# Bias rows in the step product, one convolution tile on TensorE, and one state input of layer 1 multiplied by GpSimd

## The chip, the cores and the metric

The kernel runs on all eight cores of one Trainium2 chip. Each core gets one of eight batch entries and computes alone; no core waits for another. The metric is the device time of the slowest core in microseconds (us), median of the runs. TensorE multiplies matrices, VectorE, ScalarE and GpSimd work on 128 partitions elementwise (ScalarE also evaluates exp, silu and the like), and SyncE issues the DMAs. Here every engine has its own instruction stream, and the streams meet only at semaphores.

## The reference, cut to what matters

Two layers work on x of 512 positions by 256 features per core. Each layer is a normalised and modulated attention replacement (a state-space recurrence) and a feed-forward part. What the change touches is this:

```python
# layer 0, two directions (forward, and backward on a second convolution)
xf, res = split(x @ in_proj_w.T)                 # 512 channels each
xf = silu(causal_dw_conv(xf, conv_w, conv_b))    # 4 taps
delta, B, C = split(xf @ x_proj_w.T)             # 16 rows each
delta = softplus(delta @ dt_proj_w.T + dt_proj_b)
# ... 16 states: exp(-delta*A), delta*u*B_n, scan, times C_n, summed
# layer 1, one direction, 256 channels
h = norm(x) @ w_in.T + b_in
h = silu(norm(conv1d(h, conv_w)))
Delta = softplus((h @ w_d1.T + b_d1) @ w_d2.T + b_d2)
A_bar, BX = exp(-Delta[..., None] * A), (Delta * h)[..., None] * Bm[:, :, None, :]
states = scan(A_bar, BX)                         # 16 states
y = einsum(states, Cm) + D * h
```

Behind layer 1's recurrence stand its output projection, a norm, three routed two-layer perceptrons (q, k, v) and a softmax attention.

## The kernel before, in words

Features lie on partitions and the 512 positions along the free axis. The recurrences are cut into five units of 16 states: units 0 to 3 are layer 0 (forward and backward, each 512 channels in two halves), unit 4 is layer 1. The states are numbered k = 0 to 79 through all units; layer 1 has k = 64 to 79. `GATED` is 64 and `NS` is 16. The order of every engine's work is written out by hand in one function per engine.

For one state k the engines do this. ScalarE makes the decay, exp(-delta*A), by two activations (`decay`, L523), into a slot in SBUF or, for states on GpSimd, into a PSUM bank. The input delta*u*B_k is made in one of three ways. Way one: TensorE broadcasts the row B_k to all partitions into `b_ps` (`broadcast`, L1381) and VectorE multiplies into `state_ps[k % 2]` (`state_input`, L875). Way two: ScalarE scales a transposed delta*u by B_k (`turned_input`, four activations, L545) and TensorE turns it back by eight transposes into the bank (`turned_input`, L1390). Way three: GpSimd multiplies delta*u by a row B_k that a DMA has broadcast (`state_input`, L1213, `load_b`). `on_pool(k)` and `turned(k)` choose the way, and every list of states (`DVE_INPUTS`, `POOL_INPUTS`, `TURNED_INPUTS`, `SBUF_DECAYS`) follows from them. Before, `on_pool` is never true in layer 1; there states 66, 67, 69, 70, 72, 73, 75, 76, 78 and 79 are turned, and 64, 65, 68, 71, 74 and 77 are VectorE's.

VectorE then runs the scan (`scan`, L898). GpSimd multiplies by the row C_k (`part_of_y`, L1223) and TensorE adds the product to `y_ps` by two products with the identity (`add_part`, L1412). The last state of layer 1 is finished by VectorE in `last_part` (L913 to L918).

Ahead of the first recurrence stands the front. TensorE makes four tiles of the input projection (`in_x`, L1462), in two halves of the positions: first half one of all four tiles, then half two of all four. ScalarE copies each tile to `xz` (`take_x`, L605). VectorE runs the four taps of the convolution of each tile (`conv`, L780 and L783), ScalarE applies silu (`scan_input`, L572), and TensorE accumulates the low-rank product `xp0` over the four tiles (`low_rank`, L1345). Two products of the gate, `in_z`, stand ahead of `xp0` in TensorE's order. ScalarE copies `xp0` to `xd` (L579), TensorE makes the step product `dt0` (`step_product`), and the step size follows.

The softplus of the step size is written as max(v, 0) + ln(1 + z) with z = exp(-|v|), and a correction for the rounding of 1 + z. For unit 0 and unit 4 it is done in halves on ScalarE and VectorE (`softplus_halves`, L486 to L490, and `halves`, L826 to L833, then `step_size`, L841 and L844); for units 1 to 3 by `take_step` and GpSimd. The bias of v is added in each of these instructions.

In layer 1's norm (norm 2 in the code) TensorE turns the second half's reciprocal deviations (`deviation(2, 1)`, L1318) behind two products of zeros (`keep_busy`), then sums the weights' columns (`w_sum`, L1587), then makes `w_in` in four pieces (L1596). PSUM banks are given out by the table `PLAN`; a product waits until the last reader of its bank is done.

## Time and profile before

| | us |
|---|---|
| median of 3 runs | 598.43 (598.34 to 599.22) |
| the profiled execution, its own time | 597.52 |
| its span on the slowest core (core 2) | 595.7 |
| spans of cores 0, 1, 3, 4, 5 | 594.7, 594.9, 594.5, 595.3, 594.2 |
| spans of cores 6, 7 | 571.5, 574.4 |
| mean granted clock, cores 0 to 5; 6 and 7 | 0.830 to 0.832; 0.879 and 0.876 |
| busy: TensorE, VectorE, ScalarE, GpSimd | 519.6, 420.7, 351.9, 284.7 |

1.8 us of the profiled execution lie outside the span. Every moment below is counted from the start of the span of the core named, core 2 where none is. A row of the timeline shows the start, the duration, engine, line, operation, out<-in and the count of instructions merged in it. A float32 product of 512 columns stands as two records. The granted clock is TensorE's, as a share of 2.4 GHz: 1.00 is 2.4 GHz and 0.50 is 1.2 GHz.

### The profile page before, as it was taken

Reading aid. Unit: us, or ns where it says so; the run is one execution under the profiler, and the core shown is the slowest. Engines: PE = TensorE matmul, PEld = TensorE weight load, DVE = VectorE, ACT = ScalarE, POOL = GpSimd, SP = SyncE. Lnnn points to the kernel's source line nnn. Section 1 sums busy time; section 2 is a strip of 40 time slices with the busy share of each in tenths; the row PEclk is TensorE's granted clock in tenths of the full one; section 3 lists DMA queues with packets and bytes.
Section 4 is the critical chain, followed back from the end, with each engine's and each line's share of the span. In section 5 each row is a group of like instructions: output and inputs, shape, how many; then the busy total and the mean of one; then the engine's idle time right before and its main releaser. Section 6 shows DMA issues by size and latency. Waiting matters only on the chain. (4 is left out here: it accounts for less than half of the span.)

```text
span 595.7 us, 5184 instructions; the slowest of 8 cores (571.5 to 595.7 us)
## 1 busy us (share of the span) xinstructions
PE 519.6 (87%) x1570; PEld 282.9 (47%) x1576; DVE 420.7 (71%) x504; ACT 351.9 (59%) x605; POOL 284.7 (48%) x142
## 2 busy tenths in 40 slices
PE   8979789977968696677789999995899899999997
PEld 5624235643433253333335887632555574444474
DVE  2479799999999999999998812329897444610442
ACT  4458969657998999969980531337993123400410
POOL 3003759999999999989991000031786000000000
PEclk9858678877878877879889988685688678999999
DMA  8812144426452422456741021002241005603000
GB/s 239 299 46 82 53 110 78 82 73 107 87 105 72 104 90 57 103 99 112 244 147 52 1 69 73 0 2 74 80 93 41 0 4 95 120 0 142 1 0 36
DMA packets 21756, 48.74 MB, mean 82 GB/s; under 512 B 2368, under 2 KB 5744, under 8 KB 20832
## 3 DMA queue, kind: packets, MB, share of 16 engines
q1 hardware_dynamic: 21728, 48.41, 31.8%
q8 instruction: 13, 0.21, 0.1%
q14 instruction: 15, 0.12, 0.1%
HBM read 47.63 MB, written 0.77 MB: 81 GB/s over the span
## 5 line engine op out<-in xcount | busy, mean ns | idle before, releaser
L1223 POOL TENSOR_TENSOR slots<-slots,c_rows 128x1024 f32<-128x1024 f32 x78 | 184.8, 2374 | 55.0 <-DVE slots L903 28.3
L1412 PE MATMUL y_ps<-slots,wts 128*128 128x512 f32 x312 | 173.5, 701 | 3.0 <-POOL slots L1223 3.0
L1412 PEld LDWEIGHTS y_ps<-slots,wts 128*128 128x128 f32 x312 | 66.8, 225 | 73.2 <-issue 65.9
L535 ACT ACTIVATE slots<-tail,half_a 128x512 f32<-128x512 f32 x128 | 83.2, 709 | 13.3 <-DVE tail L858 9.5
L898 DVE TENSOR_TENSOR_SCAN state_ps<-slots,state_ps 128x1024 f32<-128x1024 f32 x37 | 84.8, 2293 | 1.7 <-ACT slots L523 1.1
L903 DVE SCALAR_TENSOR_TENSOR slots<-slots,state_ps 128x1024 f32<-128x1024 f32 x64 | 77.9, 1218 | 1.6
L523 ACT ACTIVATE slots<-dd,neg_a 128x511 f32<-128x511 f32 x106 | 69.6, 709 | 1.3 <-DVE dd L841 1.3
L1213 POOL TENSOR_TENSOR slots<-dd,b_rows 128x1024 f32<-128x1024 f32 x14 | 33.1, 2365 | 36.4 <-DVE dd L844 36.4
L1390 PE MATMUL state_ps<-wts,mlp_a 128*128 128x128 f32 x152 | 24.8, 317 | 25.1 <-DVE slots L903 15.2
L523 ACT ACTIVATE state_ps<-dd,neg_a 128x511 f32<-128x511 f32 x54 | 35.0, 680 | 15.4 <-DVE state_ps L935 15.3
L448 ACT ACTIVATE scratch<-xc 128x256 f32<-128x256 f32 x20 | 7.5, 417 | 59.4 <-DVE xc L756 59.4
L898 DVE TENSOR_TENSOR_SCAN slots<-slots,state_ps 128x1024 f32<-128x1024 f32 x16 | 36.1, 2279 | 4.4 <-ACT slots L523 1.4
L1390 PEld LDWEIGHTS state_ps<-wts,mlp_a 128*128 128x128 f32 x152 | 20.1, 162 | 40.2 <-ACT mlp_a L545 35.9
L1257 POOL TENSOR_TENSOR stat<-stat,cols 128x1 f32<-128x1 f32 x2 | 1.1, 554 | 75.2 <-DVE stat L1095 75.2
L898 DVE TENSOR_TENSOR_SCAN state_ps<-state_ps,xc 128x1024 f32<-128x1024 f32 x13 | 29.8, 2292 | 4.0 <-ACT state_ps L523 4.0
L898 DVE TENSOR_TENSOR_SCAN state_ps<-state_ps,slots 128x1024 f32<-128x1024 f32 x14 | 32.1, 2291 | 0.7 <-ACT state_ps L523 0.7
L545 ACT ACTIVATE mlp_a<-mlp_a,b_t 128x256 f32<-128x256 f32 x76 | 32.1, 495 | 0.0
L1213 POOL TENSOR_TENSOR xc<-dd,b_rows 128x1024 f32<-128x1024 f32 x13 | 30.7, 2363 | 0.3 <-issue 0.2
L875 DVE TENSOR_TENSOR state_ps<-dd,b_ps 128x1024 f32<-128x1024 f32 x24 | 28.9, 1205 | 0.1
L1381 PE MATMUL b_ps<-bc,sel 96*128 96x512 bf16 x24 | 11.2, 468 | 17.9 <-DVE state_ps L875 17.9
L590 ACT ACTIVATE slots<-g_ps,cols 128x512 f32<-128x512 f32 x2 | 1.4, 687 | 30.6 <-PE g_ps L1282 30.6
L545 ACT ACTIVATE tail<-xc,b_t 128x256 f32<-128x256 f32 x40 | 17.0, 498 | 1.6 <-PE state_ps L1390 1.6
(374 smaller groups left out, 851.3 us busy)
## 6 DMA issues: line engine op xcount, KB each, us to landing
c_rows<-rows_dram SPq DMA_DIRECT2D x80, 256.0 KB, 3.6
b_rows<-rows_dram SPq DMA_DIRECT2D x27, 256.0 KB, 5.1
mlp_b<-mlps_in SPq DMA_DIRECT2D x2, 2048.0 KB, 9.5
mlp_a<-mlps_in SPq DMA_DIRECT2D x2, 2048.0 KB, 8.6
wts<-wts_in SPq DMA_DIRECT2D x1, 2080.0 KB, 17.3
wts<-wts_in SPq DMA_DIRECT2D x1, 1344.0 KB, 12.4
mlp_a<-wmod_in SPq DMA_DIRECT2D x2, 512.0 KB, 14.7
mlp_a<-wmod_in SPq DMA_DIRECT2D x1, 1024.0 KB, 20.0
```

The lines of the kernel that those rows point to most:

```text
L448: nc.scalar.activation(sq[:, c, at_half(s)], xc[:, c, at_half(s)], ACT.Square).then_inc(squared, 1)
L523: ins = nc.scalar.activation(dst[:, t, 1:L], dt[:, UNIT_SLOT[unit] + t, 1:L], ACT.Exp, scale=neg_a[:, UNIT_COL[unit] + t, n:n + 1])
L535: ins = nc.scalar.activation(ring_q[:, k % RQ, t], tail[:, UNIT_SLOT[unit] + t], ACT.Tanh, bias=HALF_LOG_1E12, scale=half_a[:, UNIT_COL[un ...
L545: ins = nc.scalar.activation(new_t[unit][i % 2][:, q], dtu_turned_at[unit][:, q], ACT.Copy, scale=b_t[:, UNIT_DIR[unit] % 2, q, n:n + 1])
L875: nc.vector.tensor_tensor(state_ps[k % 2][:], dtu[:, rng(UNIT_SLOT[unit], DH)], b_ps[:].unsqueeze(1).to_broadcast([P, DH, L]), ALU.mult).t ...
L898: nc.vector.tensor_tensor_scan(out, a, new, 0.0, ALU.mult, ALU.add).then_inc(scan_done, 1)
L903: nc.vector.scalar_tensor_tensor(ring_q[:, k % RQ], ring_q[:, k % RQ], 1.0, state_ps[k % 2][:], ALU.add, ALU.mult).then_inc(g_done, 1)
L1213: nc.gpsimd.tensor_tensor(ring_i[i % RI], dtu[:, rng(UNIT_SLOT[unit], DH)], b_rows[:, i % RB].unsqueeze(1).to_broadcast([P, DH, L]), ALU.m ...
L1223: nc.gpsimd.tensor_tensor(ring_q[:, k % RQ], ring_q[:, k % RQ], c_rows[:, k % RC].unsqueeze(1).to_broadcast([P, DH, L]), ALU.mult).then_in ...
L1381: mm(b_ps[:], state_row[:, n:n + 1].to_broadcast([96, P]), bc3[d % 2][0:96], start=True, stop=True).then_inc(b_ready, 1)
L1390: ins = nc.tensor.transpose(state_ps[k % 2][:, t, rng(q * P, P)], new_t[k // NS][i % 2][:, q, rng(t * P, P)], ident)
L1412: ins = mm(y_ps[t][:], ident, part[:, ::-1] if backward else part, start=False, stop=last, skip_group_check=True)
```

## The change

First, the bias of the step products becomes a 17th row: the weights of `dt`, `dt_b` and `d2` get the bias as a row, `xd` gets a row of ones (the activation that writes it has a column `dt_one` as its bias, or the constant in `bcd_b`), and the activations and VectorE's instructions on v lose their bias operand. In `halves` VectorE's max and the subtraction of the correction become one instruction that reads PSUM, and ln and the sum that follows are cut into two halves.

Second, tile 2 of the first convolution (`TILE_ON_PE`) is made by TensorE with four diagonal matrices (`x_diag`, made by GpSimd), and ScalarE's silu reads it from PSUM. `in_x` is made tile by tile and no longer half by half.

Third, in layer 1's norm the two products of zeros are dropped, the first piece of `w_in` stands ahead of `deviation(2, 1)`, and `w_sum` behind it, in another bank.

Fourth, state 66 is on GpSimd: its row of B is loaded ahead of layer 1's rows of C, GpSimd multiplies it ahead of its first part of y, ScalarE writes its decay to PSUM, and its turned input is gone from ScalarE and TensorE. State 69 and all later ones keep their way.

```diff
 def on_pool(k):
-    return 2 <= k < GATED and k % 2 == 0 and (...)
+    return k == GATED + 2 or 2 <= k < GATED and k % 2 == 0 and (...)
 def turned(k):
     if k >= GATED:
-        return k >= GATED + 2 and (k - GATED) % 3 != 1
+        return k > GATED + 2 and (k - GATED) % 3 != 1
...
+            ("conv_x", 1, ["s1b"], lambda j: (u_ready, TILE_ON_PE + 1)),
-            ("w_sum", 1, ["y0"], lambda j: (w_summed, 1)),
+            ("w_sum", 1, ["s0b"], lambda j: (w_summed, 1)),
...
             store_rows(2)
+            load_b(GATED + 2)
             for k in range(GATED, UN):
                 load_c(k)
...
-                act.wait_ge(half_exp, done + DH)
-                nc.scalar.activation(l, z, ACT.Ln, bias=col("one")).then_inc(sp_ln, 1)
+                for j in range(DH):
+                    act.wait_ge(half_exp, done + j + 1)
+                    nc.scalar.activation(l[:, j], z[:, j], ACT.Ln, bias=col("one")).then_inc(half_ln, 1)
...
-            for j in range(DT - 1):
+            for j in range(DT):
                 take_x(j)
             scan_input(0, 0)
-            take_x(DT - 1)
+            scan_input(0, 1)
+            scan_input(0, 2)
             take_z(0)
-            scan_input(0, 1)
+            scan_input(0, 3)
             take_z(1)
-            scan_input(0, 2)
-            scan_input(0, 3)
...
                 for j in range(DH):
-                    dve.wait_ge(half_abs, done + j + 1)
-                    nc.vector.tensor_scalar(dt[:, j], tile(name, j), col(bias, j), 0.0, ALU.add, ALU.max).then_inc(v_ready, 1)
                     dve.wait_ge(half_exp, done + j + 1)
...
-                    dve.wait_ge(v_ready, step * DH + j + 1)
-                    ins = nc.vector.tensor_tensor(dt[:, j], dt[:, j], w[:, j], ALU.subtract)
-                ins.then_inc(sp_less, 1)
+                    nc.vector.scalar_tensor_tensor(dt[:, j], tile(name, j), 0.0, w[:, j], ALU.max, ALU.subtract).then_inc(v_ready, 1)
...
-            for t in range(DT):
+            for i, t in enumerate(t for t in range(DT) if t != TILE_ON_PE):
                 dve.wait_ge(xz_ready, t + 1)
-                conv(t)
+                conv(i, t)
...
             deviation(1)
+            state_input(GATED + 2)
             for k in range(GATED, UN):
...
-            for s in range(2):
-                for j in range(DT):
-                    bank_free("in_x", j)
+            for j in range(DT):
+                bank_free("in_x", j)
+                for s in range(2):
...
+            product("conv_x", 0, [(x_diag[:, k], xz[:, TILE_ON_PE, k:k + L]) for k in range(TAPS)])
             for j in range(2):
                 in_z(j)
             low_rank(0)
...
             variance(2, 1)
-            keep_busy(SPARE[2], 2)
-            deviation(2, 1)
...
             w_in_half(0, 0)
+            deviation(2, 1)
...
```

TensorE's order in the front, where `y_ps0`, `y_ps1`, `b_ps` and `state_ps1` are the banks of the four tiles of `in_x` and the products on `h` into `state_ps0` are the first two of `in_z`. Before:

```order
L1462 MATMUL y_ps0<-h,wts 128x256 x2
L1462 MATMUL y_ps1<-h,wts 128x256 x2
L1462 MATMUL b_ps<-h,wts 128x256 x2
L1462 MATMUL state_ps1<-h,wts 128x256 x2
...
L1282 MATMUL state_ps0<-h,wts 128x512 x4
L1345 MATMUL y_ps0<-u,wts 80x512 x4
```

And after:

```order
L1482 MATMUL y_ps0<-h,wts 128x256 x4
L1482 MATMUL y_ps1<-h,wts 128x256 x4
L1482 MATMUL b_ps<-h,wts 128x256 x4
L1482 MATMUL state_ps1<-h,wts 128x256 x4
L1302 MATMUL state_ps1<-xz,scratch 128x512 x4
L1302 MATMUL state_ps0<-h,wts 128x512 x4
L1365 MATMUL y_ps0<-u,wts 80x512 x4
```

The four products on `xz` are new and stand ahead of `in_z` and of `xp0` (the products on `u`).

VectorE's order in layer 1's step size, from the splitting of the rows to the first scan. `dd` holds the step size, `slots` z and ln(1 + z), `scratch` the correction. Before:

```order
L826 TENSOR_SCALAR dd<-g_ps,cols 128x512
L828 TENSOR_SCALAR scratch<-slots 128x512
L830 TENSOR_TENSOR scratch<-scratch,slots 128x512
L833 TENSOR_TENSOR dd<-dd,scratch 128x512
L826 TENSOR_SCALAR dd<-state_ps,cols 128x512
L828 TENSOR_SCALAR scratch<-slots 128x512
L830 TENSOR_TENSOR scratch<-scratch,slots 128x512
L833 TENSOR_TENSOR dd<-dd,scratch 128x512
L841 TENSOR_TENSOR dd<-dd,slots 128x1024
L844 TENSOR_TENSOR dd<-dd,u 128x1024
```

And after:

```order
L844 TENSOR_SCALAR scratch<-slots 128x512
L846 TENSOR_TENSOR scratch<-scratch,slots 128x512
L848 SCALAR_TENSOR_TENSOR dd<-g_ps,scratch 128x512
L844 TENSOR_SCALAR scratch<-slots 128x512
L846 TENSOR_TENSOR scratch<-scratch,slots 128x512
L848 SCALAR_TENSOR_TENSOR dd<-state_ps,scratch 128x512
L856 TENSOR_TENSOR dd<-dd,slots 128x512 x2
L860 TENSOR_TENSOR dd<-dd,u 128x1024
```

Four instructions of 512 columns have become two, and the sum is in two halves. Layer 0's front has the same rows.

ScalarE's order at the start of layer 1's recurrence, where `xc<-state_ps1` is the copy of the turned delta*u, a group on `neg_a` is a decay (two activations a state) and `tail<-xc,b_t` a turned input. Before:

```order
L523 ACTIVATE slots<-dd,neg_a 128x511 x2
L710 ACTIVATE xc<-state_ps1 128x1024
L523 ACTIVATE slots<-dd,neg_a 128x511 x2
L545 ACTIVATE tail<-xc,b_t 128x256 x4
L523 ACTIVATE slots<-dd,neg_a 128x511 x2
L545 ACTIVATE tail<-xc,b_t 128x256 x4
L523 ACTIVATE slots<-dd,neg_a 128x511 x4
```

And after:

```order
L537 ACTIVATE slots<-dd,neg_a 128x511 x2
L728 ACTIVATE xc<-state_ps1 128x1024
L537 ACTIVATE slots<-dd,neg_a 128x511 x2
L537 ACTIVATE state_ps0<-dd,neg_a 128x511 x2
L559 ACTIVATE tail<-xc,b_t 128x256 x4
L537 ACTIVATE slots<-dd,neg_a 128x511 x4
```

State 66's turned input is gone, its decay goes to a PSUM bank, and state 67's turned input is the first.

## Rows read from the trace of the kernel before

**Rows 1.** Windows, core 2: busy us of PE, PEld, DVE, ACT, POOL; PEclk, DMA, GB/s

```profile
100.00:300.00 200.00, 157.25 (x467) 78.82 (x466) 194.04 (x153) 172.14 (x298) 190.64 (x83) 0.82 0.44 101
425.00:465.00 40.00, 38.78 (x123) 20.64 (x123) 31.73 (x19) 25.34 (x51) 27.46 (x12) 0.81 0.30 66
```

**Rows 2.** Chain that ended last, in order of time: layer 1's recurrence, first and last

```profile
425.51 0.42 PE b_ps L1381
...
455.89 8.42 PE y_ps L1412 x16
```

**Rows 3.** Timeline of TensorE, core 2, the front: first `in_z`, last of `xp0`

```profile
24.86 3.62 PE L1282 MATMUL state_ps<-h,wts 128*128 128x512 f32 x8
...
35.19 2.00 PE L1345 MATMUL y_ps<-u,wts 128*80 128x512 f32 x2 [1.53 <-ACT u L572]
```

**Rows 4.** Timeline of TensorE, core 4, the same two rows

```profile
25.74 4.38 PE L1282 MATMUL state_ps<-h,wts 128*128 128x512 f32 x8
...
35.71 1.29 PE L1345 MATMUL y_ps<-u,wts 128*80 128x512 f32 x2 [1.53 <-ACT u L572]
```

**Rows 5.** Windows of the front, core 2: the clock at `dt0`

```profile
36.00:40.00 4.00, 3.32 (x5) 1.09 (x4) 2.05 (x4) 1.85 (x5) 0.00 (x0) 0.50 0.07 16
```

**Rows 6.** Timelines of ScalarE and VectorE, core 2, the first step size

```profile
37.22 0.59 ACT L579 ACTIVATE xd<-y_ps 48x512 f32<-48x512 f32 x1 [0.57 <-PE y_ps L1345]
...
39.97 0.69 ACT L486 ACTIVATE slots<-y_ps,cols 128x512 f32<-128x512 f32 x1 [1.55 <-PE y_ps L1282]
...
47.25 1.23 DVE L844 TENSOR_TENSOR dd<-dd,u 128x1024 f32<-128x1024 f32 x1
```

**Rows 7.** Timeline of VectorE, core 2, layer 1's step size

```profile
403.35 0.75 DVE L826 TENSOR_SCALAR dd<-g_ps,cols 128x512 f32<-128x512 f32 x1
404.01 0.42 DVE L828 TENSOR_SCALAR scratch<-slots 128x512 f32<-128x512 f32 x1
404.46 0.69 DVE L830 TENSOR_TENSOR scratch<-scratch,slots 128x512 f32<-128x512 f32 x1
405.19 0.69 DVE L833 TENSOR_TENSOR dd<-dd,scratch 128x512 f32<-128x512 f32 x1
...
409.62 1.23 DVE L844 TENSOR_TENSOR dd<-dd,u 128x1024 f32<-128x1024 f32 x1
```

**Rows 8.** Timeline of TensorE, core 2, layer 1's norm

```profile
371.86 0.54 PE L1288 MATMUL b_ps<-zeros 128*128 128x512 bf16 x1
372.39 0.66 PE L1318 MATMUL state_ps<-wts,stat 128*128 128x128 f32 x2
...
379.35 0.31 PE L1282 MATMUL state_ps<-stat,wts 128*128 128x1 f32 x2
```

**Rows 9.** Timelines of VectorE, ScalarE and TensorE, start of layer 1's recurrence

```profile
416.05 2.29 DVE L898 TENSOR_TENSOR_SCAN slots<-slots,state_ps 128x1024 f32<-128x1024 f32 x1
419.13 2.29 DVE L898 TENSOR_TENSOR_SCAN slots<-slots,state_ps 128x1024 f32<-128x1024 f32 x1 [0.79 <-PE state_ps L1390]
421.95 2.29 DVE L898 TENSOR_TENSOR_SCAN slots<-slots,state_ps 128x1024 f32<-128x1024 f32 x1 [0.54 <-PE state_ps L1390]
...
414.09 1.33 ACT L523 ACTIVATE slots<-dd,neg_a 128x511 f32<-128x511 f32 x2
415.33 1.69 ACT L545 ACTIVATE tail<-xc,b_t 128x256 f32<-128x256 f32 x4
...
419.89 1.97 PE L1390 MATMUL state_ps<-wts,tail 128*128 128x128 f32 x8 [0.86 <-ACT tail L545]
```

**Rows 10.** Timeline of SyncE and GpSimd, and the page's DMA issues (median us to landing)

```profile
403.36 2.03 SPq L399 DMA_DIRECT2D c_rows<-rows_dram  x4
...
414.92 2.35 POOL L1223 TENSOR_TENSOR slots<-slots,c_rows 128x1024 f32<-128x1024 f32 x1 [17.60 <-DVE slots L898]
...
b_rows<-rows_dram SPq DMA_DIRECT2D x27, 256.0 KB, 5.1
```

**Rows 11.** Windows, core 2: the clock at three moments

```profile
339.00:342.00 3.00, 3.00 (x13) 2.53 (x12) 3.00 (x14) 1.33 (x4) 0.00 (x0) 0.81 0.00 0
...
420.00:425.00 5.00, 4.53 (x12) 2.55 (x12) 4.46 (x3) 5.00 (x10) 3.81 (x3) 0.61 0.19 65
...
501.00:504.00 3.00, 3.00 (x8) 1.33 (x7) 0.00 (x0) 1.15 (x2) 0.00 (x0) 1.00 1.06 185
```

More of the change, by code:

```diff
@@ L578, in low_rank @@
                 act.wait_ge(made_sem, made(f"xp{d}"))
-                nc.scalar.activation(xd[d][0:ROW_DT + NS], tile(f"xp{d}")[0:ROW_DT + NS], ACT.Copy).then_inc(xd_ready, 1)
+                rows = ROW_DT + DT_ROWS
+                nc.scalar.activation(xd[d][0:rows], tile(f"xp{d}")[0:rows], ACT.Identity, bias=col("dt_one", rows=rows)).then_inc(xd_ready, 1)
                 c_psum = tile(f"xp{d}")[ROW_C:ROWS]
@@ L1227, in _ @@
             pool.wait_ge(cols_loaded, 16)
+            for k in range(TAPS):
+                ins = nc.gpsimd.tensor_scalar(x_diag[:, k], ident, col("conv_w", TILE_ON_PE * TAPS + k), 0.0, ALU.mult, ALU.add)
+            ins.then_inc(taps_ready, 1)
             for t in range(DT):
@@ L1581, in _ @@
             variance(2, 1)
-            keep_busy(SPARE[2], 2)
-            deviation(2, 1)
-            bank_free("w_sum")
-            for j in range(DH):
-                for c in range(DH):
-                    ins = mm(tile("w_sum")[:, j:j + 1], w_in[:, c, j * P:(j + 1) * P], col("one"), start=(c == 0), stop=(c == DH - 1))
-            ins.then_inc(made_sem, 1)
             def w_in_half(j, s):
@@ L1601, in _ @@
             w_in_half(0, 0)
+            deviation(2, 1)
+            bank_free("w_sum")
+            for j in range(DH):
+                for c in range(DH):
+                    ins = mm(tile("w_sum")[:, j:j + 1], w_in[:, c, j * P:(j + 1) * P], col("one"), start=(c == 0), stop=(c == DH - 1))
+            ins.then_inc(made_sem, 1)
             w_in_half(1, 0)
```

98 lines of the change are left out of this document (57 added, 41 removed).

## The prediction, made before the changed kernel ran

> **What bounds the kernel now.** I read the windows by stage first, then the chain of waits, then the timelines at the places that the change touches.
>
> Through layer 0's recurrence VectorE is busy 194.04 of 200 us [rows 1]. Work that starts earlier there ends earlier by the same amount; nothing that the change does to TensorE or ScalarE inside this stretch is on the path. The change leaves VectorE's instructions there alone, so what counts is when the first scan starts.
>
> In layer 1's recurrence TensorE is busy 38.78 of 40 us at a granted clock of 0.81 [rows 1]. The chain of waits that ended last runs through TensorE alone from 425.51, the broadcast of row B of state 71, to 455.89 + 8.42 = 464.31 [rows 2]. That broadcast waits until VectorE has multiplied state 68's input. So a gain ahead of that point counts in full, and one behind it counts only in TensorE's own work, which the change leaves as it is from there on: state 66's transposes and its neighbours' lie ahead of 425.51.
>
> So the change is four local ones: the front, layer 1's norm, layer 1's step size, and the start of layer 1's recurrence.
>
> **The front.** A record of 512 columns takes 8.42 / 16 = 0.526 us at 0.81 [rows 2], so 0.426 at 1.00 and 0.853 at 0.50. Before, TensorE waits for the last tile: `xp0`'s last two records start at 35.19 behind 1.53 us of waiting and end at T = 37.19 on core 2 [rows 3], at 37.00 on core 4 [rows 4]. Four convolutions in a row on VectorE set that. After, tile 2's convolution is gone from VectorE, but TensorE has 8 records for it, 8 for two `in_z`, 8 for `xp0`, in that order and all behind `in_x`, which ends where `in_z` starts now: 24.86 on core 2, 25.74 on core 4 (its records are the same and only change order). VectorE and ScalarE are through with the other tiles by then: VectorE's third convolution can start when ScalarE has copied the last tile, loaded silu's table and freed the first buffer, by my estimate near 27.6, and its four instructions need some 2.8 us, so it ends near 30.5, ahead of the 33 at which TensorE could use it. TensorE becomes the bound. On core 4 the 4.38 us for 8 records say that the 0.81 is there from the start [rows 4]: 25.74 + 24 x 0.526 = 38.4, which is 1.4 later than before. On core 2, whose 3.62 us are full speed [rows 3]: 24.86 + 3.5 + 16 x 0.526 = 36.8, 0.4 earlier.
>
> Behind T the step product runs now at 0.50 [rows 5], after TensorE has waited for the tiles: from the copy of `xd` at 37.22 to the first activation of the softplus at 39.97 [rows 6], which is T + 2.8. After, TensorE comes to it from unbroken work, so I take 0.81: two records at 1.05 and not 1.71, T + 2.1. VectorE starts 1.3 later, when |v| (0.69) and exp (about as long) are done, at T + 3.4, then needs per half 0.45 + 0.73 + 0.67 by the starts in [rows 7] (the new instruction, which reads PSUM, taken at the 0.67 that L826, which reads PSUM too, has to its next; between 0.61 and 0.75), 3.7 in all, and two sums of 0.7: T + 8.5. Now its product with u starts at 47.25 [rows 6], T + 10.1. The gain is 1.5; with the clock still at 0.50 it is 0.9. With T: 0.4 + 1.5 = 1.9 on core 2, -1.4 + 1.5 = 0.1 on core 4. Since core 4 ends 0.4 behind core 2's 595.7 today, it would become the slowest, and the maximum gains 0.5. Cores differ in when 0.81 sets in, so I take **0.8**, between 0 and 1.9.
>
> **Layer 1's norm.** Two products of zeros stand at 371.86, `deviation(2, 1)` at 372.39, and four more steps follow without a gap until the product with the mean at 379.35 [rows 8]. The same steps start with a piece of `w_in` at 371.8 now, which uses the time of the zeros: 372.39 - 371.8 gives **0.6**. The second half of h comes later by that piece, 1.2 us; it is needed for the fourth step and for the statistics, whose result waits 4 us for 379.35 today, so this is hidden. Between 0 and 0.8.
>
> **Layer 1's step size.** VectorE is without a gap from 403.35 to 409.62, 6.27 us [rows 7]. After it is 2 x (0.45 + 0.73 + 0.67) + 2 x 0.7 = 5.1. ScalarE is ahead with exp and ln. The gain is **1.1** (0.9 to 1.2), and everything up to the recurrence, the turning of delta*u too, starts from that product.
>
> **The start of layer 1's recurrence**, in today's moments. State 66's scan starts at 419.13, 0.79 behind the end of state 65's, for its transposes [rows 9]. After, its input is GpSimd's: row B is issued where the rows C are, at 403.36, and lands 5.1 later, near 408.5 [rows 10]; delta*u is there at 410.85; the multiply takes 2.35 and ends at 413.2, while GpSimd's first part waits until 414.92 today [rows 10]. It is hidden; without that cover it would cost its 2.35. The rows C are one issue later, hidden by the same slack. State 66's decay is in ScalarE's order behind state 65's, which starts at 414.09; it needs VectorE's memset behind state 65's input, near 416.1, and lasts 1.3: 417.4, ahead of the scan of 65 that starts at 416.12 and ends at 418.35. So scan 66 starts 0.8 earlier. State 67's turned input starts then at 417.4 and not 418.15, its transposes at 419.1 and not 419.89, and scan 67 at 421.15 and not 421.95 [rows 9]. So do state 68's input and the broadcast at 425.51. The 8 transposes themselves (1.97 at the half clock) were in TensorE's idle time and give nothing more. Gain 0.8. The clock rises to 0.81 inside 420 to 425, whose mean is 0.61 [rows 11]: 1.8 us at 0.81, so at 423.2, 2.3 ahead of the chain. With less work ahead of it the rise may come at the chain's start and cost 0.2: **0.6**.
>
> **The clock's stretch.** On cores 0 to 5 the clock falls from 1.00 to 0.81 at 339 and rises again near 501, in unbroken matmuls at both ends (busy 3.00 of 3.00) [rows 11]. If these moments stay while the work moves up, 2.7 us less of other work lie inside, and 0.19 of what TensorE work takes their place is lost: **-0.4**.
>
> The Trainium skill has a rule on this level (TensorE: Matmul & The Clock Gate, Part 1: The HAM clock gate): a peak-current limiter takes a die to 13/16 of the clock when several of its cores run matmuls, "and holds it while the load lasts". By that rule the stretch would move with the work and the -0.4 would be nothing. The trace does not bear the rule out here: the 0.81 ends amid unbroken load, and two cores of one die never have it behind 339.
>
> **The sum.** 0.8 + 0.6 + 1.1 + 0.6 - 0.4 = 2.7 us. The profiled execution's own time is 597.52 (span 595.7 and 1.8 around it) and would become 594.8; that is 0.9 under the median of 598.43, so against the median I forecast 595.7. The terms' ends give 0 + 0 + 0.9 - 1.5 (below) - 0.4 = 1 us slower at worst and 1.9 + 0.8 + 1.2 + 0.8 = 4.7 faster at best.
>
> **The rivals.** (1) The front gains in full: the 0.81 sets in late on every core. Then T is 24.8 + 24 x 0.426 = 35.0, 2.2 earlier, and the sum is 2.7 - 0.8 + 2.2 + 1.5 = 5.6, time 592.8. Against it: core 4 has it from the start. Half of it: 594. Chance 0.12.
>
> (2) TensorE stays at 0.50 into layer 1's recurrence: it has one group of transposes less ahead of the rise, which comes today amid the second group and the first part of y. If the rise comes only 6 us behind the chain's start, 6 x (1 - 0.50/0.81) = 2.3 is lost, that term is -1.5, and the time is 597.8, no change. Chance 0.08.
>
> (3) **Slower:** the front runs at 0.50. All 24 records are on the path now, where 16 had cover; each costs 0.33 more than at 0.81, 7.9 in all. From the eighth on the gain of 2.7 is gone; with all, 603.6. For it: the clock is 0.50 at 36 to 40 [rows 5]. Against it: that follows waits of TensorE which the change fills. Chance 0.05.
>
> (4) The 0.81 lasts beyond 501. The 92 us behind it, all TensorE's, would take 22 us more. It decides from 12 us on (12 x 0.23 = 2.8). Nothing in the change speaks for it. Chance 0.03.
>
> (5) State 66 does not do what it says: its row or its decay is late, the term is 0, the time 596.3. Chance 0.05.
>
> (6) The 0.81 stretch moves with the work: 595.3. This is the page's rule as a mechanism. Chance 0.1, taken from the forecast's.
>
> **How the numbers follow.** The forecast has 0.56, the rivals 0.12, 0.08, 0.05, 0.03, 0.05, 0.1, and 0.01 is left for a run whose slowest core has no 0.81 behind 339, as cores 6 and 7. A measurement of this kernel can tell 0.2%, 1.2 us, from no change. Faster by more (under 597.2): the forecast less 0.02, (1), (5), (6) in all 0.82. Within: (2) and those 0.02, 0.10. Slower (over 599.6): (3) and (4), 0.08. The range of 8 in 10 reaches from 593.2, which leaves half of (1) out, to 598.0, which takes (2) in.
>
> **What would show it.** `xp0` ends between 36.5 and 38.5 with no wait of TensorE ahead of it, and `dt0` at 0.81; the product with u follows T by 8.5. From 403.35's counterpart to that product 5.1. Scan 66 follows scan 65 without a gap, and so does the counterpart of 425.51 by 0.8 less. Wrong would be: `xp0` later than 39, a clock of 0.50 behind the counterpart of 425.51, a wait of scan 66 for GpSimd or ScalarE, or VectorE idle in layer 0's recurrence by more than now.

## The result, and the profile after

The changed kernel takes 597.04 us (median of 8 executions), the kernel before beside it 598.90. The ratio, taken from the executions that no die spent in a slower state, is 0.9961, 95% interval 0.9949 to 0.9974. That is 2.3 us less, where 2.7 was forecast (595.7; the measured ratio on 598.43 gives 596.1).

The cores of the profiled execution, and the windows that answer to [rows 1], [rows 5] and [rows 11], of core 6, the slowest:

```profile
core 0: 594.5 us, clock 0.834
core 2: 567.8 us, clock 0.916
core 6: 594.6 us, clock 0.833
```

```profile
100.00:300.00 200.00, 159.51 (x477) 80.61 (x476) 194.71 (x154) 172.76 (x300) 190.63 (x82) 0.83 0.41 101
425.00:465.00 40.00, 38.48 (x118) 19.80 (x116) 31.73 (x23) 22.95 (x45) 25.82 (x11) 0.81 0.18 60
...
36.00:40.00 4.00, 3.23 (x7) 0.84 (x6) 0.16 (x1) 1.88 (x4) 0.00 (x0) 0.81 0.00 0
...
415.00:420.00 5.00, 2.69 (x10) 2.10 (x10) 4.10 (x3) 5.00 (x11) 3.85 (x3) 0.50 0.17 56
420.00:425.00 5.00, 3.57 (x14) 2.07 (x13) 4.91 (x3) 5.00 (x12) 3.85 (x2) 0.78 0.39 107
```

The bounds are the same: VectorE through layer 0's recurrence, TensorE in layer 1's. Cores that keep full speed behind 339 us end 19 to 27 us earlier and don't count.

**The front.** Timelines of TensorE and VectorE, core 6, for [rows 3] to [rows 6]:

```profile
26.31 4.38 PE L1302 MATMUL state_ps<-xz,scratch 128*128 128x512 f32 x8
30.51 4.38 PE L1302 MATMUL state_ps<-h,wts 128*128 128x512 f32 x8
34.71 4.37 PE L1365 MATMUL y_ps<-u,wts 128*80 128x512 f32 x8
...
42.50 3.78 PE L1302 MATMUL state_ps<-h,wts 128*128 128x512 f32 x4
46.08 3.18 PE L1302 MATMUL g_ps<-h,wts 128*128 128x512 f32 x4
49.08 0.44 PE L1401 MATMUL b_ps<-bc,sel 96*128 96x512 bf16 x1
```

```profile
47.48 1.23 DVE L860 TENSOR_TENSOR dd<-dd,u 128x1024 f32<-128x1024 f32 x1
49.62 1.23 DVE L891 TENSOR_TENSOR state_ps<-dd,b_ps 128x1024 f32<-128x1024 f32 x1 [0.92 <-PE b_ps L1401]
...
53.16 2.27 DVE L914 TENSOR_TENSOR_SCAN state_ps<-slots,state_ps 128x1024 f32<-128x1024 f32 x1
```

TensorE's three groups run unbroken at 0.81 up to T = 39.08, and the product with u follows by 8.4. The prediction named "later than 39" as a sign of being wrong. But `in_x` starts 1.2 later on this core than on core 2 before (17.40 and 16.19); in core 2's moments T is 37.9. Then comes a wait that the prediction does not have: the row of state 0 stands behind `in_z(2)` and `in_z(3)`, and VectorE waits 0.92 for it.

The wait goes with some 7 us of clock at 0.50 behind T, as on core 6 from 42 to 48 us. The cores 0, 4, 5, 6 and 7 have both. Cores 2 and 3 (at full speed) and core 1 have neither, and cores 0 to 2 of the run with state 66 turned, whose front is the same, have 3 us at 0.50 and no wait. On core 1 the clock stays at 0.81, and these rows of TensorE and VectorE are:

```profile
41.46 2.39 PE L1302 MATMUL state_ps<-h,wts 128*128 128x512 f32 x4
43.67 2.28 PE L1302 MATMUL g_ps<-h,wts 128*128 128x512 f32 x4
45.77 0.43 PE L1401 MATMUL b_ps<-bc,sel 96*128 96x512 bf16 x1
```

```profile
46.76 1.23 DVE L860 TENSOR_TENSOR dd<-dd,u 128x1024 f32<-128x1024 f32 x1
48.02 1.23 DVE L891 TENSOR_TENSOR state_ps<-dd,b_ps 128x1024 f32<-128x1024 f32 x1
```

The row is in time there, and the first scan starts 34.4 behind `in_x`, where the same core of the kernel before has 35.7.

**Layer 1.** Timelines for [rows 8] (TensorE), [rows 7] (VectorE), [rows 9] and [rows 10], core 6:

```profile
372.23 1.78 PE L1612 MATMUL state_ps<-h,wts 128*128 128x256 f32 x4
373.80 0.63 PE L1338 MATMUL state_ps<-wts,stat 128*128 128x128 f32 x2
...
379.35 0.37 PE L1302 MATMUL state_ps<-stat,wts 128*128 128x1 f32 x2
```

```profile
403.41 0.43 DVE L844 TENSOR_SCALAR scratch<-slots 128x512 f32<-128x512 f32 x1
403.87 0.69 DVE L846 TENSOR_TENSOR scratch<-scratch,slots 128x512 f32<-128x512 f32 x1
404.60 0.69 DVE L848 SCALAR_TENSOR_TENSOR dd<-g_ps,scratch 128x512 f32<-128x512 f32 x1
...
408.37 1.23 DVE L860 TENSOR_TENSOR dd<-dd,u 128x1024 f32<-128x1024 f32 x1
...
414.45 2.29 DVE L914 TENSOR_TENSOR_SCAN slots<-slots,state_ps 128x1024 f32<-128x1024 f32 x1
416.65 2.26 DVE L914 TENSOR_TENSOR_SCAN slots<-state_ps,slots 128x1024 f32<-128x1024 f32 x1
419.81 2.29 DVE L914 TENSOR_TENSOR_SCAN slots<-slots,state_ps 128x1024 f32<-128x1024 f32 x1 [0.90 <-ACT slots L537]
```

```profile
403.43 0.34 SPq L404 DMA_DIRECT2D b_rows<-rows_dram  x1
...
409.67 2.36 POOL L1229 TENSOR_TENSOR slots<-dd,b_rows 128x1024 f32<-128x1024 f32 x1 [12.29 <-DVE dd L860]
```

The step size is 408.37 - 403.41 = 4.96 long, 6.27 before. State 66's multiply is hidden and its scan has no gap. The scan of state 67 waits, 0.90 where it was 0.54. The chain (for [rows 2]) starts with the broadcast of state 71's row at 423.37. That is 2.14 earlier than before, and 3.35 earlier counted from the start of `in_x`; the forecast's four gains make 3.1.

So that start offsets of the cores drop out, I read distances between markers. Core 2 before against core 6 after, us:

| from, to | before | after | change | forecast |
|---|---|---|---|---|
| start of in_x, first scan | 35.85 | 35.76 | -0.1 | -0.8 |
| first scan, scan of 32 | 141.59 | 141.81 | +0.2 | 0 |
| scan of 32, end of layer 0's recurrence | 125.59 | 124.66 | -0.9 | 0 |
| to layer 1's product with the mean | 60.12 | 59.72 | -0.4 | -0.6 |
| to the copy of `xd` | 20.47 | 20.53 | +0.1 | 0 |
| to the product with u | 9.80 | 8.49 | -1.3 | -1.1 |
| to the scan of 68 | 15.82 | 14.95 | -0.9 | -0.6 |
| to the last part of y | 38.94 | 38.94 | 0 | 0 |
| to the end | 131.28 | 132.26 | +1.0 | +0.4 |

The sum of the changes is -2.3. Core 0 has the front at +1.0 (35.17 and 36.14) and its scans 32 to 48 at -0.3.

### The profile page after: what moved, and what is told of

Read it like the earlier page. It is cut to its first block and busy times, and to the rows that moved or that the text cites. A ratio compares the mean times of both kernels' runs of the same rounds, so it can differ in the third digit from the quotient of the medians.

```text
span 594.5 us, 5179 instructions; the slowest of 8 cores (567.8 to 594.6 us)
## 1 busy us (share of the span) xinstructions
PE 520.9 (88%) x1569; PEld 284.3 (48%) x1574; DVE 415.1 (70%) x499; ACT 349.7 (59%) x603; POOL 288.2 (48%) x147
## 5 line engine op out<-in xcount | busy, mean ns | idle before, releaser
L537 ACT ACTIVATE slots<-dd,neg_a 128x511 f32<-128x511 f32 x104 | 68.3, 708 | 0.1
L1229 POOL TENSOR_TENSOR slots<-dd,b_rows 128x1024 f32<-128x1024 f32 x15 | 35.5, 2364 | 48.1 <-DVE dd L860 48.1
L537 ACT ACTIVATE state_ps<-dd,neg_a 128x511 f32<-128x511 f32 x56 | 36.3, 681 | 15.6 <-DVE state_ps L951 15.5
L914 DVE TENSOR_TENSOR_SCAN slots<-slots,state_ps 128x1024 f32<-128x1024 f32 x15 | 33.9, 2279 | 3.6 <-ACT slots L537 2.3
L559 ACT ACTIVATE tail<-xc,b_t 128x256 f32<-128x256 f32 x36 | 15.3, 495 | 1.8 <-PE state_ps L1410 1.8
```

What stands on the lines that cost most here:

```text
L537: ins = nc.scalar.activation(dst[:, t, 1:L], dt[:, UNIT_SLOT[unit] + t, 1:L], ACT.Exp, scale=neg_a[:, UNIT_COL[unit] + t, n:n + 1])
L559: ins = nc.scalar.activation(new_t[unit][i % 2][:, q], dtu_turned_at[unit][:, q], ACT.Copy, scale=b_t[:, UNIT_DIR[unit] % 2, q, n:n + 1])
L914: nc.vector.tensor_tensor_scan(out, a, new, 0.0, ALU.mult, ALU.add).then_inc(scan_done, 1)
L1229: nc.gpsimd.tensor_tensor(ring_i(k), dtu[:, rng(UNIT_SLOT[unit], DH)], b_rows[:, i % RB].unsqueeze(1).to_broadcast([P, DH, L]), ALU.mult). ...
```

## The experiments

Twelve kernels ran, four to a chip. On the second and third chip the clock's 0.81 behind 339 us was absent or short on most cores, and every kernel's time is lower for it, the kernel before's too. A time is therefore read only against the kernel before beside it, and most of what follows rests on distances between markers, with the cores named where they differ.

**Front 1: state 0's row ahead of the last gates**

```diff
+            pe.wait_ge(sel_loaded, 16)
+            broadcast(0)
             in_z(2)
             in_z(3)
-            pe.wait_ge(sel_loaded, 16)
-            broadcast(0)
```

> The changed kernel with one move on TensorE: the broadcast of row B of state 0 stands ahead of in_z(2) and in_z(3), right behind the step product dt0. Main theory (the row took the place of the product with u as what VectorE waits for): in the changed kernel VectorE is idle for 0.92 us ahead of state 0's input, and the first scan starts 5.69 behind the product with u. Here it starts 4.80 behind it, 0.9 earlier, and the time is 0.9 less than the changed kernel's, near 596.1. Rival (ScalarE is the bound: its first decay ends at 53.1, when the first scan starts at 53.16): the wait moves to ScalarE, the first scan starts at the same place within 0.2 and the time is the same. In both, in_z(2) and in_z(3) end 0.3 to 0.4 later, which is in idle time of ScalarE.

Measured: 597.40 us against 599.37, ratio 0.9945 (0.9911 to 0.9978). The product with u follows T by 8.4 to 8.7 at 0.81. On cores 2, 3 and 5 the first scan follows it by 4.80 to 4.95, on cores 0, 1 and 4 still by 5.54 to 5.63. ScalarE, then VectorE, on core 0:

```profile
49.25 0.60 ACT L627 ACTIVATE res<-g_ps 128x512 f32<-128x512 f32 x1 [0.71 <-PE g_ps L1302]
...
51.74 1.33 ACT L537 ACTIVATE slots<-dd,neg_a 128x511 f32<-128x511 f32 x2
```

```profile
53.10 2.30 DVE L914 TENSOR_TENSOR_SCAN state_ps<-slots,state_ps 128x1024 f32<-128x1024 f32 x1 [0.70 <-ACT slots L537]
```

Both theories hold, each on its cores; the time tells neither, since its interval overlaps the changed kernel's. The row's wait is gone everywhere. Where the clock is at 0.50 for 7 us (39 to 46 on cores 1 and 4, 41 to 48 on core 0) and not 3, `in_z(3)` ends late, ScalarE's silu of it, a table load and the first decay follow in its queue, and the scan waits for them at the same place. In the changed kernel these two waits end together (ScalarE's decay at 53.11, the scan at 53.16).

**Front 2: the front of before, in the changed kernel**

```diff
-            for j in range(DT):
-                bank_free("in_x", j)
-                for s in range(2):
+            for s in range(2):
+                for j in range(DT):
+                    bank_free("in_x", j)
...
-            product("conv_x", 0, [(x_diag[:, k], xz[:, TILE_ON_PE, k:k + L]) for k in range(TAPS)])
```

(and VectorE's four convolutions and ScalarE's order with it)

> The changed kernel with the front of the kernel before: in_x half by half, all four convolutions on VectorE, no convolution on TensorE, ScalarE's order of the tiles as before. The bias rows, the three-instruction halves and all of layer 1's changes stay. The prediction had the front at 0.8 us of gain, 0.4 less than nothing of it from T on a core that has the clock at 0.81 from the start and 1.5 from the shorter step size. Main theory (24 records of TensorE at 0.81 set T, 1.4 later than before, and the row of state 0 is now late): the first scan starts 35.2 behind the start of in_x, as in the kernel before (the row's broadcast is there no earlier than it was), where the changed kernel has 36.1; the time is 0.5 to 0.9 less than the changed kernel's. Rival (the front gave its 0.8, and the layers behind gave less): the first scan starts 36.9 or later behind in_x, and the time is 0.8 more.

Measured: 596.94, ratio 0.9967 (0.9944 to 0.9990), the changed kernel's within the intervals. The first scan starts 35.2 to 35.7 behind `in_x` on five cores and 36.3 to 36.7 on the other three (mean 35.9); the changed kernel's six cores at 0.81 have 34.4 to 36.1 (mean 35.4). T comes at 20.1 to 21.7, the product with u 9.8 to 10.0 behind it.

The equal times do not say that the new front gives nothing. This run has five records more in VectorE's queue, and with them 19 follows 18 by 4.64 and 67 follows 66 by 2.81, together 0.7 less than in the changed kernel, for a reason that is not the front's (the place in the queue, below). Less these 0.7, the new front would give some 0.7 by the time and 0.5 by the means of the markers. Cores of one kernel differ by more than that, so neither a gain nor a loss is shown.

**Front 3: all gates behind the step product**

```diff
-            for j in range(2):
-                in_z(j)
             low_rank(0)
             for j in range(DH):
                 step_product(0, j)
-            in_z(2)
-            in_z(3)
             pe.wait_ge(sel_loaded, 16)
             broadcast(0)
+            for j in range(DT):
+                in_z(j)
```

(ScalarE's four silus stand between the decay and the gate of state 0, and the diagonals of unit 0 behind state 0)

> The changed kernel with all four in_z behind the step product dt0 and the broadcast of state 0's row on TensorE, and their silu on ScalarE between the decay and the gate of state 0. So xp0 has 16 records of 0.526 us ahead of its end behind in_x instead of 24. Main theory (TensorE's unbroken records set T): T comes 4.2 earlier, 17.7 behind the start of in_x on cores at 0.81 instead of 22.0, the product with u follows by 8.4, and the first scan by 4.8, which is 30.8 behind in_x and 5.3 less than in the changed kernel. On the time, if the stretch at 0.81 of the clock ends at a fixed moment, 0.19 of 5.3 is lost again at its end: 4.3 less than the changed kernel, near 592.7; if it moves with the work, 5.3 less, 591.7. Rival 1: VectorE's and ScalarE's tiles set T (u of tile 3), then T gains under 2. Rival 2: ScalarE, which has 4.7 us of silu and two table loads more between its first decay and its first gate, holds up the first states, and what the front gains is waited for again by state 4, where VectorE waits 3.85 us for ScalarE in the changed kernel: the time is then the same within 1.

Measured: 594.76, ratio 0.9920 (0.9891 to 0.9949). T comes 17.3 behind `in_x` on core 0 where the changed kernel has 22.1; the product with u follows by 8.39 and the first scan by 4.80, at 30.5, 5.6 earlier. So TensorE's unbroken records did set T. But states 0 to 4 take 23.33 instead of 20.13:

```profile
52.20 1.23 DVE L893 TENSOR_TENSOR state_ps<-dd,b_ps 128x1024 f32<-128x1024 f32 x1 [2.50 <-PE b_ps L1403]
...
70.76 2.30 DVE L916 TENSOR_TENSOR_SCAN state_ps<-state_ps,xc 128x1024 f32<-128x1024 f32 x1 [3.98 <-ACT state_ps L536]
```

State 1's row stands behind `in_z(3)` and a backward convolution, and state 4 waits for ScalarE as it did. So 2.4 of the 5.6 is left, and the time is 2.4 less than the changed kernel's by the ratios, where 4.3 to 5.3 was expected. Of these, 0.7 can be from VectorE's queue: with one record less ahead, 19 follows 18 by 4.64 and 67 follows 66 by 2.81 here too.

**Layer 1: state 66 turned again**

```diff
-    return k == GATED + 2 or 2 <= k < GATED and k % 2 == 0 and (...)
+    return 2 <= k < GATED and k % 2 == 0 and (...)
```

> The changed kernel with state 66 as in the kernel before: its input turned by ScalarE and TensorE, no row B and no multiply of GpSimd for it. Main theory: the scan of state 66 waits again for its transposes, 3.08 behind the scan of state 65 instead of 2.21, and the scan of state 67 follows 2.82 behind that instead of 3.16; so state 68's input comes 0.5 later, and the time is 0.5 to 0.9 more than the changed kernel's (the prediction had 0.8 less 0.2). The 0.35 us by which the scan of state 64 follows the product with u sooner in the changed kernel (2.58 against 2.93) may belong to it too. Rival (the end of TensorE's chain does not depend on it, since TensorE reaches the rise of the clock no earlier): the time is the same within 0.3.

Measured: 596.71, ratio 0.9969 (0.9907 to 1.0032), too wide to tell. The markers do: on the cores at 0.81, scan 66 follows 65 by 3.02 to 3.31 instead of 2.21, and 67 follows 66 by 2.82 instead of 3.16. From scan 65 to scan 67 that is 5.84 to 6.13 against 5.37, 0.5 to 0.8 in all. The changed kernel's 5.37 holds the 0.36 of the next experiment, which this run does not have; without it state 66 on GpSimd gives 0.8 to 1.1. The 2.58 from the product with u to the scan of 64 stays, so that part is not state 66's.

**A place in VectorE's queue: ten and eleven records more**

```diff
+            for i in range(10):
+                nc.vector.memset(stat[rng(32 * (i % 4), 32), rng(90 + i // 4, 1)], 0.0)
             split(0)
             halves(0)
```

> The changed kernel with ten one-column memsets of unused cells on VectorE more, in the 7.8 us in which it waits for xp0 in the front, so that every later record of VectorE moves ten places down its queue and nothing else changes. What it tests: in the traces so far VectorE starts the record with number 187 (counted in its own queue from 0) and the one with number 571 some 0.36 us late in all eight cores, whatever stands there, unless that record is a semaphore wait that is passed while the record ahead is still being worked on. In the kernel before, 571 is state 64's input (the scan of 64 comes 2.93 behind the product with u); in the changed kernel 187 is the scan of state 19 (5.00 behind the scan of 18 instead of 4.64) and 571 is the scan of state 67 (3.16 behind the scan of 66, of which 0.36 would be this). Theory of the place in the queue: with ten records more, 187 and 571 are semaphore waits under a running record, so the scan of 19 follows at 4.64, 67 at 2.80, 64 at 2.58 behind the product with u, and the time is 0.7 less than the changed kernel's. Rival (the changed kernel's waits for ScalarE or TensorE cause both): 5.00 and 3.16 stay, and the time too.

> As the run with ten memsets, with eleven. Theory of the place in the queue: record 187 is now the scan of state 17, record 571 the multiply of state 64's input. So the scan of state 17 follows that of 16 by 0.36 more than in the changed kernel, the scan of state 64 comes 2.93 behind the product with u, as in the kernel before, and not 2.58; 19 follows 18 at 4.64 and 67 follows 66 at 2.80. The time is the changed kernel's within 0.1. Rival: nothing moves against the changed kernel: 5.00, 3.16 and 2.58.

The scan of state 19 in the changed kernel (core 6), then with ten memsets (core 0), each with what stands ahead of it:

```profile
142.67 0.06 DVE L951 MEMSET state_ps<- 128x2 f32 x1
143.08 2.29 DVE L914 TENSOR_TENSOR_SCAN state_ps<-slots,state_ps 128x1024 f32<-128x1024 f32 x1 [0.35 <-issue]
```

```profile
142.05 0.06 DVE L951 MEMSET state_ps<- 128x2 f32 x1
142.09 2.29 DVE L914 TENSOR_TENSOR_SCAN state_ps<-slots,state_ps 128x1024 f32<-128x1024 f32 x1
...
404.27 2.27 DVE L914 TENSOR_TENSOR_SCAN slots<-state_ps,slots 128x1024 f32<-128x1024 f32 x1
407.08 2.29 DVE L914 TENSOR_TENSOR_SCAN slots<-slots,state_ps 128x1024 f32<-128x1024 f32 x1 [0.54 <-issue]
```

With ten, 19 follows 18 by 4.64 (5.00) and 67 follows 66 by 2.81 (3.16), on all eight cores. With eleven, both too, and the scan of state 17 is late instead: 5.97 behind 16, where it was 5.60, in the row "0.28 <-issue":

```profile
130.97 2.30 DVE L914 TENSOR_TENSOR_SCAN state_ps<-slots,state_ps 128x1024 f32<-128x1024 f32 x1 [0.28 <-issue]
```

One expectation missed: the scan of 64 stayed at 2.58. Record 571 is the multiply of its input there, and it starts 0.04 behind the record ahead. So the number alone does not make a record late; in the kernel before, too, record 187 (a scan) has no gap. The run with four-instruction halves (below) moves the scan of state 65 to 571 without having been made for it, and there, on all eight cores, that scan is the late one, 3.85 behind 64 instead of 3.50:

```profile
401.83 2.29 DVE L915 TENSOR_TENSOR_SCAN slots<-slots,state_ps 128x1024 f32<-128x1024 f32 x1 [0.43 <-issue]
```

So 571 is late as the scan of 64 (before), of 67 (changed) and of 65, and 187 as the scan of 19 and, with eleven, of 17. The times, 582.3 and 591.4 against 596.0, mix executions with and without the 0.81 and say nothing on 0.7 us.

**Layer 1: the norm's order, and the four-instruction halves**

```diff
+            keep_busy(SPARE[2], 2)
+            deviation(2, 1)
+            bank_free("w_sum")
...
             w_in_half(0, 0)
-            deviation(2, 1)
-            bank_free("w_sum")
...
             w_in_half(1, 0)
```

> The changed kernel with layer 1's norm in the order of the kernel before on TensorE: two products of zeros, deviation(2, 1) and w_sum ahead of the first piece of w_in, and w_sum in its old bank. Theory of the prediction: the product with the mean comes 0.6 later (0.5 to 0.8) behind the end of layer 0's recurrence on cores at 0.81, and the time is 0.6 more than the changed kernel's. Rival (TensorE's clock falls to 0.50 sooner without the zeros, so that what the order gains is lost in slower records, or the wait of VectorE for deviation(2, 1) sets the statistics): within 0.2 of the changed kernel.

Measured on its two cores at 0.81: 60.42 and 60.48 from the end of layer 0's recurrence to the product with the mean. The changed kernel has 59.72 in its own run, and the run with eleven memsets, the same order on the same chip, 59.77 and 59.84. So the new order gives 0.65, the forecast's 0.6. At full speed it gives 1.45 (52.17 and 50.73). Its time (592.53) has no interval.

```diff
-                    nc.vector.scalar_tensor_tensor(dt[:, j], tile(name, j), 0.0, w[:, j], ALU.max, ALU.subtract)
+                    nc.vector.tensor_scalar(dt[:, j], tile(name, j), 0.0, None, ALU.max)
...
+                    nc.vector.tensor_tensor(dt[:, j], dt[:, j], w[:, j], ALU.subtract)
```

> The changed kernel with the softplus halves on VectorE in four instructions each (max, w, w - z, v - w) and one sum of both halves, as in the kernel before; the bias rows stay. Theory of the prediction: in layer 1 the stretch from the first of them to the product with u is 6.1 to 6.3 us instead of 4.96, 1.2 to 1.3 more, and that goes through to the end: the time is 1.2 more than the changed kernel's, and another 0 to 0.9 in the front, where the wait for the row of state 0 and ScalarE's first decay (it ends at 53.11, the first scan starts at 53.16) take the place of what the shorter step size gives. Main theory on the front: in the front nothing of it counts, the first scan starts 36.1 behind the start of in_x as in the changed kernel (up to 36.5). Rival: in the front it costs the same 1.2, 37.3 behind the start of in_x.

Measured: 593.42, ratio 0.9929 (0.9863 to 0.9995), on a chip whose times are mixed. From the copy of `xd` to the product with u 9.81 instead of 8.48: 1.33, as expected. In the front 9.67 behind T instead of 8.35, and the first scan 4.80 behind that: 1.33 more there too. That is the rival, on cores at full speed, where state 0's row is in time in the changed kernel as well. At 0.81 no run tells it.

**Towards a faster kernel**

> The changed kernel itself once more, beside the three that follow on one chip, so that they can be compared with it. Expected: a ratio to the kernel before inside the earlier interval of 0.995 to 0.997, the scan of state 19 again 5.00 behind that of 18, 67 again 3.16 behind 66, and the wait of VectorE for ScalarE ahead of state 4's scan 3.85 us.

Measured: 585.01 against 587.73, ratio 0.9963 (0.9926 to 1.0000). 5.00 and 3.16 again on every core.

```diff
-CONV1_AT, U1_AT, XP1_AT, XD1_AT, SPLIT1_AT, STORE1_AT = 1, 2, 3, 3, 4, 6
+CONV1_AT, U1_AT, XP1_AT, XD1_AT, SPLIT1_AT, STORE1_AT = 1, 3, 3, 3, 5, 6
```

> The changed kernel with one move: ScalarE's silu of the backward direction's tiles 2 and 3, with a table load ahead of it and one behind it, stands behind the decays of states 4 and 5 and no longer ahead of them, and the split of the backward rows on VectorE one state later. What it tests: whether layer 0's first states wait for ScalarE's order, in both kernels (VectorE waits 3.85 us ahead of the scan of state 4, and the decay of state 4, 1.3 us, comes behind those 3.9 us of silu and tables). Theory: the scan of state 4 follows the scan of state 0 by 16.3 us instead of 20.14, the wait does not come back at the split or at the gate of state 7 by more than 0.6, and the time is 3.2 to 3.85 less than the changed kernel's. Rival: VectorE waits the same 3.85 at the split of the backward rows, whose source is late by the same move: time the same within 0.5.

(ScalarE's copy of the backward rows goes behind the moved silus, too)

Measured: 586.10, ratio 0.9982 (0.9922 to 1.0043). The scan of 4 follows that of 0 by 16.19, as expected, and then 4 to 8 take 23.3 to 24.4 instead of 19.0. VectorE on core 5:

```profile
76.41 0.68 DVE L813 CAST bc<-g_ps 32x512 bf16<-32x512 f32 x1 [2.24 <-ACT xd L597]
...
80.99 2.30 DVE L919 TENSOR_TENSOR_SCAN state_ps<-state_ps,slots 128x1024 f32<-128x1024 f32 x1 [1.74 <-ACT state_ps L537]
```

The rival holds. ScalarE's next decay waits in its queue behind the copy of the backward rows, which waits 4.75 for TensorE, which waits for the silu that was moved.

```diff
+            for j in range(3):
+                in_z(j)
+            broadcast(1)
+            in_z(3)
             conv_b(0)
-            broadcast(1)
             conv_b(1)
```

(and `conv_b(2)` behind state 3's row; all gates behind the step product)

> The run with all in_z behind the step product, with two more moves on TensorE: the broadcast of state 1's row ahead of in_z(3), and that of state 3 ahead of the third backward convolution. In the run with in_z behind, the scan of state 4 came 23.3 behind the scan of 0 on cores at 0.81 instead of 20.14, since state 1's input waited 2.50 us for its row, which stood behind in_z(3) and a convolution. Theory: that wait goes, and states 0 to 4 take 20.1 to 20.5; T 17.4 behind the start of in_x, the first scan 30.5 behind it; so 5.0 to 5.5 less than the changed kernel up to state 4, and a time 4.5 to 5.5 less. Rival: the decay of state 1 on ScalarE, which ends at 52.1 there, 4.7 behind the start of the first scan, sets the same place: states 0 to 4 then take 21 or more.

Measured: 582.07 us (7 executions, 579.97 to 586.68), 2.9 less than the changed kernel beside it and 5.7 less than the kernel before; no interval of a ratio came with it. T comes 15.8 to 17.1 behind `in_x`, and states 0 to 4 take 21.6. The time is short of the 4.5 to 5.5 expected, and 0.7 of it can again be VectorE's queue (4.64 and 2.81). State 1's row is in time now, and ScalarE is the next, at state 3, as the rival had it:

```profile
61.98 2.30 DVE L916 TENSOR_TENSOR_SCAN state_ps<-slots,state_ps 128x1024 f32<-128x1024 f32 x1 [1.19 <-ACT slots L536]
```

> Both: all in_z and the rows as in the run before this one, and ScalarE's silu group of the backward tiles 2 and 3 behind the decays of states 4 and 5, the split one state later. Theory: the gains add, since one lies ahead of the first scan and the other between the scans of states 0 and 4: first scan 30.5 behind in_x, states 0 to 4 in 16.3 to 16.8, together 8.5 to 9.3 less up to there; at the end the time is 7.5 to 9 less than the changed kernel's, since some of the earlier work lies at the lower clock around 339 and 501. Rival: TensorE, which has four in_z more behind the first scan, is late with the backward low-rank product, and the split waits for it: less than 7 in all.

Measured: 582.40, ratio 0.9888 (0.9820 to 0.9956), 2.6 less than the changed kernel. States 0 to 4 take 17.6 and 4 to 8 take 23.3 to 24.6: the group of silus only moves the wait, and of the 7.5 to 9 expected the rival's "less than 7" came. By their medians both versions are faster than both kernels; an interval shows it only for this one against the kernel before. Which of the two is better, these runs don't tell.

## Why the prediction was right, and where it was wrong

**The time** lies 0.4 by the ratio from the forecast and inside its range. That is luck in part, since misses cancel: the front, the norm, the way to `xd` and the clock's stretch gave 1.6 less than forecast, and the step size, the start of layer 1 and layer 0, for which nothing was forecast, gave 1.2 more.

**The front, forecast 0.8, measured 0.1 on the two cores compared.** Its steps up to the product with u held: 24 unbroken records, T later on a core with 0.81 from the start (20.8 to 22.1 behind `in_x`, where the kernel before has 20.1 to 21.0), the product 8.5 behind it (8.4). The step that failed is the one that carries the gain of 1.5 behind T on to the first scan. The gain is there at the product with u (10.06 behind T, now 8.39), but from this product to the first scan 4.80 has become 5.69: I let the scan follow as before, without asking when state 0's row is there. On core 4 of the kernel before it was already the last to come:

```profile
48.51 1.23 DVE L875 TENSOR_TENSOR state_ps<-dd,b_ps 128x1024 f32<-128x1024 f32 x1 [0.19 <-PE b_ps L1381]
```

So a shorter step size could give nothing there, and T came later as well. In the changed kernel the wait for the row takes 0.92 (the row at 49.62 above), and ScalarE's first decay stands right behind it (front 1). Both go with the 7 us of clock at 0.50 behind T, which the prediction priced for the step product alone. On core 1, which stays at 0.81, the first scan follows the product with u by 4.80 and the front gains 1.3.

**The norm, 0.6:** right, 0.4 in the two cores compared and 0.65 in the runs on one chip. The way from there to `xd` stays the same within 0.1, so nothing new is waited for behind it.

**The step size, 1.1:** right in kind, 1.3 in size. The sum of 5.1 took the new instruction at 0.67; it takes 0.61 up to the next, and the two single sums 1.37 up to the product.

**The start of the recurrence, 0.6:** 0.87. State 66 does what was said, and GpSimd hides it. Scan 67 did not follow by the forecast 0.8 but by 0.5; the rest is the 0.36 in VectorE's queue (the run with ten memsets has 2.81), which had stood ahead of the scan of 64 before (2.93, now 2.58) and now stands ahead of 67. The cost of 0.2 for the clock's rise did not come: the clock is 0.50 from 415 to 420 and 0.78 from 420 to 425, so the rise is over when the chain starts. Rival (2) fell.

**Layer 0, forecast nothing:** -0.9 and +0.2 on these cores. Part of it are such places in the queue (+0.36 at state 19). The rest goes with where the clock falls to 0.50 in the 230s and 250s, which differs from core to core of one kernel. Core 2 has 65.63 for the scans 32 to 48, where the cores of the kernel before have 64.96 to 65.66, so the -0.9 is in part the choice of this core. That the clock causes it was not tried and stays open.

**The clock's stretch, -0.4:** its mechanism was right, its size was not. The sum itself is small: 0.19 of 2.7 is 0.5, and the work ahead moves by the four gains, 3.1, which makes 0.6. The 0.81 ends at 499 to 501 before and at 501 after, although the work came earlier, and at 498 to 502 in the four kernels of the first chip, of which the third has its last part of y 2 us earlier still (460.2 on core 0, 462.1 in the changed kernel). So rival (6) fell. Four cores of that third run are exceptions: on cores 4 and 5 it lasted to the end, 608 us, so what rival (4) describes does occur, and on cores 6 and 7 it ended at 344. The Trainium skill (TensorE: Matmul & The Clock Gate, Part 1: The HAM clock gate) has the limiter hold the level "while the load lasts"; here it ends amid unbroken matmuls, and in the repeat on the third chip it lasts from 339 to 344 on core 0:

```profile
339.00:342.00 3.00, 3.00 (x13) 2.57 (x12) 0.71 (x4) 1.40 (x4) 0.00 (x0) 0.82 0.00 0
345.00:350.00 5.00, 5.00 (x25) 4.41 (x24) 0.48 (x1) 0.82 (x2) 0.00 (x0) 1.00 0.37 88
```

Core 7 of the changed kernel shows the term by itself. Its last part of y ends 41.4 ahead of the end of the 0.81, where core 2 of the kernel before has 36.5. The 4.9 more cost 0.19 x 4.9 = 0.9, and from there to its end core 7 takes 0.9 more; at 0.50 the two are for the same 10 us. On core 6 the same sum gives 2.0 x 0.19 = 0.4 of the +1.0.

The rest there goes with a fall to 0.50 inside the stretch. Windows 485 to 489 us, core 2 before, then core 6 and core 7 after:

```profile
485.00:489.00 4.00, 3.58 (x22) 2.58 (x22) 1.95 (x7) 1.43 (x5) 0.00 (x0) 0.81 0.00 0
```

```profile
485.00:489.00 4.00, 3.78 (x11) 2.23 (x10) 2.22 (x6) 1.20 (x2) 0.00 (x0) 0.55 0.02 4
```

```profile
485.00:489.00 4.00, 4.00 (x17) 2.46 (x16) 1.30 (x2) 0.69 (x1) 0.00 (x0) 0.81 0.02 4
```

At 0.55 instead of 0.81 these 4 us would lose 4 x (1 - 0.55 / 0.81) = 1.3 of work; of the +1.0 only some 0.6 is left for it. Cores 3 and 5 of the kernel before fall there too, and core 3 has the shortest last stretch of its kernel's cores at 0.81 all the same, as its clock is at 0.50 only from 468 to 471, where core 2's is to 478. So what this fall costs by itself is not shown. From the last part of y to the last update of x by its product the cores at 0.81 take 127.0 to 128.2 before and 129.0 to 129.7 after. Why three of the changed kernel's four cores at 0.81 (0, 1 and 6) fall there was not tried.

## What to carry to other kernels

When a chain is made shorter, list what else the instruction at its end waits for, and when each of these is there today: where a row is already 0.19 late, a chain made 1.3 shorter gives nothing. A transfer or a broadcast that only waits its turn in an engine's queue belongs ahead of the work that has time, and with it the rows of the next states. Moving work back in a queue only pays if nobody soon waits for that work: the silu group moved by one state came back whole within two states.

## What the runs showed that I had not expected

Scans of VectorE start 0.36 us late where they stand at certain numbers of its queue (all its records counted from 0, semaphore waits too), on all cores alike, whatever clock they are granted, and the profile shows nothing that they wait for ("issue") or a longer wait for what they waited for anyway. The numbers are 187 and 571 in the changed kernel and 571 in the kernel before (the scan of 64) and in the run with four-instruction halves (the scan of 65); ten one-column memsets ahead removed both, and eleven moved the first to another scan. A record with one of these numbers is not always late: with ten memsets both are semaphore waits that the queue passes while a scan or a multiply runs, with eleven 571 is a multiply that starts on time, and in the kernel before 187 is a scan that does. What such a place is was not found out. An edit that adds or removes instructions moves these places and so can change the time by 0.36 a place, in either sign, far from the edit; five of the experiments above (the front of before, all gates behind, the four-instruction halves and the last two) carry such 0.7 that is not their idea's.

How long the 0.81 lasts differs between the chips as well: the same changed kernel took 597.04 us in its first run and 585.01 on the third chip, where the 0.81 behind 339 is short, at a ratio to the kernel before of 0.9961 and 0.9963.
